# A three-engine attention pipeline: which probability tiles VectorE turns and which TensorE turns, and a batch loop written out

## The edit

Within a window, the tiles that VectorE turns go from steps 0, 1, 4, 5 to steps 0, 2, 4, 6 (head 0 of every query tile), and those that TensorE turns from steps 2, 3, 6, 7 to steps 1, 3, 5, 7 (head 1). The moved tiles go over DRAM in two halves (query tiles 0-1, then 2-3), each sent in one transfer of 1 KB rows and fetched in four, where before all four tiles went together in four transfers of 2 KB rows each way. The fetched first half has two buffers, the second one. The value product stays at step 5, as two groups of 16 matmuls. The output projection goes from steps 0-3 of window 1 and `psV` to steps 2, 3, 4, 6 and `psA`, and the work behind it (residual, statistics, normalising) three steps later. Three of the value projections change step. The loop over a layer's batches is unrolled on all engines, so no register holds the previous batch any more. Raw weights land in other buffers.

```diff
-        prob_t = sb("prob_t", [P, 3, T, 2, P])
-        blocks = sb("blocks", [P, 2, 4, T, 2, 2, Q])
-        moved = sb("moved", [P, 4, T, 2, 2, Q])
+        prob_t = sb("prob_t", [P, 2, T, T, P])
+        blocks = sb("blocks", [P, 2, 4, T, 2, Q])
+        moved = sb("moved", [P, 3, 4, T, 2, Q])
...
-        v_bank = (psA, psB, psA, psA, psA, psB, psA, psB)
-        v_at = {(0, 6): 4, (2, 2): 5, (2, 4): 6, (5, 2): 7}
+        v_bank = (psA, psB, psA, psA, psA, psB, psB, psB)
+        v_at = {(0, 6): 4, (1, 5): 5, (2, 2): 6, (2, 5): 7}
...
-        MOVES, TURNS = (0, 1, 4, 5), (2, 3, 6, 7)
+        MOVES, TURNS = (0, 2, 4, 6), (1, 3, 5, 7)
+        PV_AT = {5: (0, 1)}
+        out_at = {(1, 2): 0, (1, 3): 1, (1, 4): 2, (1, 6): 3}
...
@@ sync
-                def move_blocks(w):
+                def send(w, g):
                     sp.wait_ge(s_blk, blk_count)
+                    sp.dma_start(crossing[w % 2, g].rearrange("b p x -> p b x"),
+                                 blocks[:, g].rearrange("p b c t i -> p b (c t i)")).then_inc(s_sent[g], 16)
+                    sp.reg_add(blk_count, blk_count, 2)
+                def fetch(w, g):
+                    if g == 1:
+                        sp.wait_ge(s_pv, pv_count)
+                    sp.wait_ge(s_sent[g], sent_count)
                     for b in range(4):
...
+                    def window(w):
+                        send(w, 0)
+                        fetch(w, 0)
+                        send(w, 1)
+                        send_rec(w)
+                        fetch(w, 1)
+                        spread_rec(w)
...
@@ scalar
-            act.activation(prob_t[:, 2 if s >= 4 else w % 2, :, s % 2, :],
+            act.activation(prob_t[:, w % 2, :, s // 2, :],
                            psT.rearrange("p (c q) -> p c q", c=T), ACT.Copy).then_inc(s_ca, 1)
...
@@ tensor
-                def prob_v(it, w):
+                def prob_v(it, w, g):
                     p = (w - 1) % HP
...
+                    pe.wait_ge(s_ca, it * NB + 4 * w + (1 if g or not w else -1))
+                    pe.wait_ge(s_mov[g], (it * HP + w) * 64 + 1)
+                    for n in range(T):
+                        for h, r in enumerate(halves):
+                            c = slice(p % 4 * P + h * DH, p % 4 * P + (h + 1) * DH)
+                            left = v_tok[:, p // 4, n, c]
+                            if h == 1:
+                                to = psV[r, g * 2 * P:(g + 1) * 2 * P].rearrange("p (t q) -> p t q", t=2)
+                                right = prob_t[:, p % 2, n, 2 * g:2 * g + 2, :]
+                            else:
+                                to = psV[r, g * 2 * P:(g + 1) * 2 * P].rearrange("p (t a i) -> p a t i", t=2, a=4)
+                                right = moved[:, 2 if g else p % 2, :, n]
+                            mm = pe.matmul(to, left, right, start=(n == 0), stop=(n == T - 1))
                     mm.then_inc(s_pv, 1)
...
-                    with pe.Fori(0, B - 1) as b:
-                        batch(l * B + b, True)
-                    batch(l * B + B - 1, False)
+                    for b in range(B):
+                        batch(l * B + b, b + 1 < B)
```

More of the change, by code:

```diff
@@ L358, in transformer @@
         pos = z_feat
-        qk_raw = blocks[:, 0].rearrange("p b c h t i -> p (b c h t i)")
-        v_raw = prob_t[:, 0].rearrange("p c h q -> p (c h q)")
+        qk_raw = v_tok[:, 0].rearrange("p t n -> p (t n)")
+        v_raw = prob_t[:, 0, 0:2].rearrange("p c t q -> p (c t q)")
         rec_out = nc.dram_tensor("rec_out", (2, 2 * T, 4, Q), F32, kind="Internal").ap()
-        crossing = nc.dram_tensor("crossing", (2, 4, P, 4 * P), F32, kind="Internal").ap()
+        crossing = nc.dram_tensor("crossing", (2, 2, 4, P, 2 * P), F32, kind="Internal").ap()
         w_raw = (qk_raw[:, 0:H * DH], qk_raw[:, H * DH:], v_raw)
@@ L397, in transformer @@
         s_T, s_ca, s_init = sem("probT"), sem("copied_act"), sem("zeroed")
-        s_blk, s_mov = sem("blocks"), [sem(f"moved{b}") for b in range(4)]
-        s_sent = [sem(f"sent{b}") for b in range(4)]
+        s_blk = sem("blocks")
+        s_sent, s_mov = [sem(f"sent{g}") for g in range(2)], [sem(f"moved{g}") for g in range(2)]
         s_pos = sem("pos")
@@ L473, in early_pool @@
         def early_pool(pool):
-            for t in (vu_pad[:], v_tok[:], h_tok[:, B * T:, :]):
+            for t in (vu_pad[:], v_tok[:, 1], h_tok[:, B * T:, :]):
                 pool.memset(t, 0.0).then_inc(s_zero, 1)
@@ L499, in load_tail, with send_rec @@
                         load_rows(sp, l)
-                def move_blocks(w):
+                def send(w, g):
                     sp.wait_ge(s_blk, blk_count)
-                    for b in range(4):
[L505 to L518, removed]
+                    sp.dma_start(crossing[w % 2, g].rearrange("b p x -> p b x"),
[5 more added lines that the diff above has]
+                    sp.wait_ge(s_sent[g], sent_count)
+                    for b in range(4):
+                        sp.dma_start(moved[b * Q:(b + 1) * Q, 2 if g else w % 2].rearrange("p a c t i -> p a (c t i)"),
+                                     crossing[w % 2, g, b].rearrange("(a j) x -> j a x", a=4))\
+                          .then_inc(s_mov[g], 16)
+                    if g == 1:
+                        sp.reg_add(pv_count, pv_count, 2)
+                        sp.reg_add(sent_count, sent_count, 16)
+                def send_rec(w):
                     sp.wait_ge(s_rect, rect_count)
@@ L523, in spread_rec @@
                     sp.reg_add(rect_count, rect_count, 1)
+                def spread_rec(w):
                     sp.wait_ge(s_rsent, rsent_count)
@@ L531, in layer @@
                 def layer(l, last):
+                    def window(w):
[5 more added lines that the diff above has]
+                        spread_rec(w)
                     for w in range(HP):
-                        move_blocks(w)
-                        spread_rec(w)
+                        window(w)
                         load_tail(l, w)
[L536 to L539, removed]
+                    for w in range(HP * (B - 2)):
+                        window(w % HP)
                     for w in range(HP):
@@ L545, in layer @@
                             load_pos(sp)
+                            sp.wait_ge(s_pv, (l + 1) * B * HP * 2 - 4)
                             load_qk(sp, l + 1)
-                        move_blocks(w)
-                        spread_rec(w)
+                        window(w)
                     if not last:
-                        sp.wait_ge(s_pv, (l + 1) * B * HP + 1)
+                        sp.wait_ge(s_pv, (l + 1) * B * HP * 2 + 2)
                         load_v(sp, l + 1)
@@ L557, in _ @@
                 sp.reg_mov(rsent_count, 64)
[L558 to L562, removed]
+                sp.reg_mov(blk_count, 2)
+                sp.reg_mov(pv_count, 4)
+                sp.reg_mov(sent_count, 17)
+                for g in range(2):
+                    sp.sem_inc(s_mov[g], 1)
+                    sp.sem_inc(s_sent[g], 1)
                 with sp.Fori(0, L - 1) as l:
@@ L616, in residual, with batch @@
                     pool.tensor_copy(h_tok[:, bass.ts(slot, T), :], y[:]).then_inc(s_res, 1)
-                def batch(it, more):
+                def batch(it, slot, more):
                     for w in range(HP):
@@ L621, in batch @@
                             k_low(it, w + 1)
-                        if w == 1:
+                        if w == 2:
                             root(it * 2 + 1)
-                        if w == 2:
                             pool.wait_ge(s_w, tail_weights(it))
@@ L629, in batch @@
                             scale_rows(pool, it * 2 + 2, 2, 3, s_hn)
-                            residual(pool.snap(prev, min_val=0, max_val=B))
+                            residual(slot)
                 with pool.Fori(0, L) as l:
@@ L641, in _ @@
                     k_low(l * B, 0)
-                    with pool.Fori(0, B - 1) as b:
-                        batch(l * B + b, True)
-                        pool.reg_mov(prev, b)
-                    batch(l * B + B - 1, False)
+                    for b in range(B):
+                        batch(l * B + b, b - 1 if b else pool.snap(prev, min_val=0, max_val=B), b + 1 < B)
                     pool.reg_mov(prev, B - 1)
@@ L691, in relu, with batch @@
                         .then_inc(s_f1c, 1)
-                def batch(it, follower):
+                def batch(it, slot, follower):
                     more = follower is not None
@@ L712, in batch @@
                             if n == T:
-                                act.wait_ge(s_pv, it * HP + 2)
+                                act.wait_ge(s_pv, it * HP * 2 + 4)
                             v_out(it, n, v_bank[n])
@@ L721, in batch @@
                             ht_turns.wait()
```

(73 more changed lines are left out.)

4 lines of the change are left out of this document (2 added, 2 removed).

## The computation

```
L, H, D, DH, DF = 4, 16, 128, 64, 512        # x: (4, 512, 128) float32
for i in range(L):
    q, k, val = split(h @ W_qkv[i])           # 16 heads of 64
    kr = (r @ W_r[i])                         # positions
    AC = einsum("bqhd,bkhd->bhqk", q + u, k)
    BD = einsum("bqhd,khd->bhqk", q + v, kr)
    prob = softmax((AC + BD) / sqrt(DH))
    vec = einsum("bhqk,bkhd->bqhd", prob, val)
    h = layer_norm(h + vec @ W_o[i], ln1_g[i], ln1_b[i])
    h = layer_norm(relu(h @ W_ff1[i] + b_ff1[i]) @ W_ff2[i] + b_ff2[i], ln2_g[i], ln2_b[i])
```

## Baseline

| what | before |
|---|---|
| median of 3 runs | 2505.3 us (2497.87 to 2509.86) |
| profiled execution | 2509.47 us, span 2507.7 us |
| TensorE (PE) busy | 2174.7 us, 87% |
| VectorE (DVE) busy | 1564.0 us, 62% |
| ScalarE (ACT) busy | 1455.3 us, 58% |
| GpSimd (POOL) busy | 358.4 us, 14% |
| DMA, share of 16 engines | 47.4%, 327.04 MB |
| mean granted TensorE clock | 0.96 |

### One profiled run, no edit

The page is one execution under the profiler, slowest core; times in us unless marked ns, Lnnn a source line. Parts: engine busy times, 40 slices in busy tenths (PEclk is TensorE's granted clock), DMA queues, the critical chain, the costliest instruction groups (busy, mean ns, idle before and its releaser), DMA issues. The chain is left out here.

```text
span 2507.7 us, 47921 instructions
## 1 busy us (share of the span) xinstructions
PE 2174.7 (87%) x14040; PEld 1427.2 (57%) x14040; DVE 1564.0 (62%) x4291; ACT 1455.3 (58%) x3188; POOL 358.4 (14%) x294
## 2 busy tenths in 40 slices
PE   5988888988989898979888898978888889867998
PEld 2655555654555555645555555535555556546997
DVE  6666667665666666656766667656657666654125
ACT  4666656665665656656656566556656566624452
POOL 4111111111111111111101011121111110102000
PEclk9999989999999999999999999999999899988999
DMA  3565545553554545563655555554555455560000
GB/s 79 156 166 143 158 116 156 147 161 109 160 163 141 142 133 151 152 177 88 166 145 152 134 148 154 148 157 119 161 147 158 121 147 152 152 173 2 0 0 17
DMA packets 262008, 329.22 MB, mean 131 GB/s; under 512 B 39464, under 2 KB 126896, under 8 KB 261296
## 3 DMA queue, kind: packets, MB, share of 16 engines
q1 hardware_dynamic: 261808, 327.04, 47.4%
HBM read 191.15 MB, written 135.79 MB: 130 GB/s over the span
## 5 line engine op out<-in xcount | busy, mean ns | idle before, releaser
L808 DVE CUSTOM_DVE_ANT_0 prob<-bank,kr_bias 128x512 f32<-128x512 f32 x1024 | 681.6, 674 | 600.4 <-PE bank L1017 585.0
L674 ACT ACTIVATE prob<-prob,neg_max 128x512 f32<-128x512 f32 x1024 | 737.8, 721 | 360.0 <-DVE neg_max L808 358.3
L681 ACT ACTIVATE prob_t<-bank 128x512 f32<-128x512 f32 x512 | 300.3, 586 | 428.2 <-PE bank L1017 428.2
L1017 PE MATMUL bank<-ident,prob 128*128 128x128 f32 x2048 | 345.8, 293 | 173.8 <-ACT prob_t L681 173.8
L1017 PEld LDWEIGHTS bank<-ident,prob 128*128 128x128 f32 x2048 | 222.5, 144 | 365.2 <-ACT prob_t L681 269.6
L817 DVE STREAM_TRANSPOSE blocks<-prob 128x512 f32<-128x512 f32 x512 | 357.8, 699 | 36.1 <-issue 36.1
L605 POOL TENSOR_TENSOR k_lo<-k_sum,k_hi 128x512 fp32r<-128x512 f32 x128 | 163.4, 1277 | 1456.6 <-DVE k_hi L796 1456.6
L1007 PE MATMUL bank<-k_hi,q_hi 64*128 64x512 f32 x1024 | 262.4, 509 | 30.4 <-DVE neg_max L808 30.4
L1045 PE MATMUL bank<-prob_t,v_tok 128*64 128x256 f32 x2064 | 270.1, 407 | 19.7 <-ACT v_tok L669 15.7
L1045 PE MATMUL bank<-moved,v_tok 128*64 128x256 f32 x2064 | 246.6, 381 | 3.1 <-DMA moved<-crossing 3.1
L1045 PEld LDWEIGHTS bank<-prob_t,v_tok 128*64 128x64 f32 x2064 | 146.0, 146 | 137.9 <-issue 53.0
(11 more groups left out here) (174 smaller groups left out, 2793.3 us busy)
## 6 DMA issues: line engine op xcount, KB each, us to landing
crossing<-blocks SPq DMA_DIRECT2D x512, 256.0 KB, 2.5
moved<-crossing SPq DMA_DIRECT2D x512, 256.0 KB, 4.5
rec_row<-rec_out SPq DMA_DIRECT2D x256, 128.0 KB, 3.0
rec_out<-rec_t SPq DMA_DIRECT2D x512, 1.0 KB
blocks<-in_L_attn_W_qkv SPq DMA_DIRECT2D x4, 1024.0 KB, 7.2
o_w<-in_L_attn_W_o SPq DMA_DIRECT2D x5, 512.0 KB, 4.3
f_w<-in_L_attn_W_ff SPq DMA_DIRECT2D x10, 256.0 KB, 3.1
kr_feat<-in_L_attn_W_r SPq DMA_DIRECT2D x4, 512.0 KB, 3.9
```

What stands on the lines that cost most here:

```text
L674: act.activation(prob[:, j % N_PROB, :], prob[:, j % N_PROB, :], ACT.Exp, scale=-1.0, bias=neg_max[:, j % N_PROB:j % N_PROB + 1], accum_ou ...
L681: act.activation(prob_t[:, 2 if s >= 4 else w % 2, :, s % 2, :], psT.rearrange("p (c q) -> p c q", c=T), ACT.Copy).then_inc(s_ca, 1)
L808: dve.tensor_tensor_reduce(prob[:, j % N_PROB, :], psS[j % N_SC][:], kr_bias[:, 2 * (w % HP) + a, :], -SCALE, 3e38, ALU.add, ALU.min, neg_ ...
L1017: mm = pe.transpose(psT[:, n * P:(n + 1) * P], prob[:, j % N_PROB, n * P:(n + 1) * P], ident[:])
```

## On the chip

Slower: a run takes 0.73% more time than it did.

The changed kernel took 2518.54 us (median of 5 runs, 2513.89 to 2523.89) against 2499.21 us before (median of 5). The ratio is 1.0073, 95% interval 1.0041 to 1.0105: slower by 0.7%, where 6% faster was forecast. Its profiled execution took 2523.04 us, with a span of 2520.9 us.

A forecast was written before the change was run, and what follows sets the result against it. The prediction took TensorE to bound the attention windows. From 2505 us it subtracted 115 us for the transpose wait and 35 us for the written-out loop, giving 2355 us, range 2300 to 2430.

The forecast's parts named there:

- 35 us for the loop: Batch loop: straight code removes the back edges, 4.85 us each, eight making 39 us, of which 35 us were taken.
- 115 us for the tile order: Attention windows: a score block between any two transposes wins about 115 of TensorE's 173.8 us waiting for ScalarE's copy.
- an echo that goes with the copy: Attention windows: VectorE's 585.0 us of waiting for transposes merely echoes TensorE's wait, as probability buffers come free with them.
- VectorE and ScalarE have a third to spare: Attention windows: TensorE is busy 87% of the span, while VectorE and ScalarE have a third to spare.
- The output projection now waits for q_lo in window 1.: Window 1: this wait is one reason the rest of the 173.8 us returns; no size of its own.
- the other 59 of the 173.8 us: Windows: the part not won, as VectorE and ScalarE come near 80% and the output projection waits for q_lo.
- kept each engine's work as it was: All engines: the amount of work stays the same, with four tiles turned by each, 32 value matmuls, same bytes.
- The moved tiles' trip over DRAM costs nothing if it lands in time.: DRAM trip: smaller rows cost nothing if the fetched half lands before step 5 of the next window.
- the rival that it lands 1.5 us too late in every window: Second fetch late in 128 windows: 192 us lost against 150 won, about 2547 us; slower had chance 0.06.
- The layer's start, which the prediction called untouched: Layer's start: the prediction said the change leaves it and the experts untouched.

## Looking back

### Why the prediction was wrong

**The main cause.** VectorE makes q_lo, the low part of the next window's queries, once in every window, and TensorE's scores need it. In the kernel before TensorE never waited for it, in the changed kernel 105 us. Two things did this, and they ate more than the 54 us that the written-out loop gave. First, the change also moved the output projection and the residual's norm (the tail) to later steps, and that cost 3.6% (89 us): with that part alone put back, the changed kernel took 2441.35 us, 0.9716 of the kernel before, instead of 1.0073. Second, the new order of the tiles was worth little while the value product stayed in one uninterrupted visit of TensorE: the windows were closed into a loop through that visit and VectorE's list up to q_lo. With the product in two visits, at steps 3 and 5, and nothing else altered, the changed kernel took 2348.07 us, 0.9348 of the kernel before.

**The balance.** Each figure is the step from one measured ratio to the next. The loop over batches written out in the kernel before: 1 to 0.9786, 54 us faster. Then the new tile order with the halves over DRAM, the new buffers and the moved value projections: 0.9786 to 0.9716, 17 us faster; these two kernels ran side by side, at 2456.21 and 2441.35 us, and every run of the second was faster than every run of the first. Then the moved tail: 0.9716 to 1.0073, 89 us slower. The sum is +18 us, the measured result. The forecast had 35 us for the loop, 115 us for the tile order, and for the tail no term of its own.

**TensorE bounds the windows, so 115 of its 173.8 us of waiting for the transpose copy are won as time.** This is the step that failed. The wait did shrink by 104 us, to 69.7. But the time did not follow, because idle time of the busiest engine is only worth the distance to the next thing that would have stopped it, and that stood close by. In the changed kernel TensorE waited 78.9 us (score blocks) and 26.2 us (output projection) for q_lo. The tile order without the moved tail shows it alone, against the kernel before with its loop written out: the wait for the copy fell from 170.6 to 75.1 us, a wait of 56.2 us for q_lo came up, TensorE's whole idle time fell by 32.9 us, and its busy time rose by 18.3 us, with 174.0 us at the lower clock against 119.5. That leaves 15 us of the 115. Nor was VectorE's 585.0 us of waiting for TensorE's transposes an echo that goes with the copy: in the changed kernel it waited 557.7 us for score blocks instead. One round of the loop through the value product, first from the timeline of TensorE in the changed kernel, then from that of VectorE (start, length, what, idle before it and what ended that):

```profile
194.51 0.51 PE L1016 MATMUL bank<-k_hi,q_hi 64*128 64x512 f32 x2 [0.93 <-DVE q_lo L796]
...
196.96 0.43 PE L1049 MATMUL bank<-moved,v_tok 128*64 128x256 f32 x1
...
201.04 0.50 PE L1016 MATMUL bank<-k_hi,q_hi 64*128 64x512 f32 x2
...
208.75 2.02 PE L1056 MATMUL bank<-o_w,attn 128*128 128x128 f32 x16 [1.58 <-DVE q_lo L796]
```

```profile
202.23 0.69 DVE L818 CUSTOM_DVE_ANT_0 prob<-bank,kr_bias 128x512 f32<-128x512 f32 x1 [4.20 <-PE bank L1016]
...
207.70 0.74 DVE L796 SCALAR_TENSOR_TENSOR q_lo<-bank,rec_and_consts,q_hi 128x512 fp32r<-128x512 f32 x1
```

TensorE starts a score block when q_lo is there (194.51), issues the whole value product (196.96 to 201.0), and only then the score block (201.04) that VectorE has been without for 4.20 us. VectorE then has 6.2 us of its list to do, bias, reciprocals, normalising, block transposes, k, up to the end of the next q_lo (202.23 to 208.44), and TensorE waits for that. A round is 14.07 us here and 13.6 us in the plainest windows, against 14.3 to 14.8 us before the change. Neither engine is busy all the time, and neither can be said to be the bound; the loop is. One more VectorE operation of 0.7 us in each window showed it: between the value product and q_lo (step 0) it cost 86 us, just ahead of the time in which VectorE runs dry (step 6) nothing (ratios 1.0415 and 1.0022, against 1.0073 without it). "VectorE and ScalarE have a third to spare" was true of their sums and false of that stretch.

**The output projection now waits for q_lo in window 1.** The prediction named this wait, but only among what keeps the other 59 of the 173.8 us; the norm that moved along was not in it. Together they were the largest single cost, 89 us. The projection waits because it now writes psA, the bank from which VectorE makes q_lo. In the projection's window TensorE waits 1.58 us for q_lo as above; in the next, the residual's statistics and variances stand ahead of q_lo in VectorE's list and TensorE waits 2.38 us. Moving only the norm behind q_lo took the changed kernel from 1.0073 to 0.9851, 55 us. Up to 14 us of the 55 was a collision: the 128x4 operation that finishes the variances took 1.06 us from 229.26 us on, while GpSimd's k_lo ran from 229.01 to 230.29 us, and 0.17 us where the two did not meet; the two met in all 16 batches of the changed kernel. The Trainium skill says in "SBUF — State Buffer", section "Who interferes with whom", that VectorE and GpSimd share a port pair under an exclusive lock that such an operation can need, and that the later comer waits for the other to end. The trace agrees: both end within 0.04 us of each other.

**The two costs overlap.** In the kernel with the value product in two visits the variances still stand ahead of q_lo and still take 1.06 us, yet TensorE waits for q_lo before score blocks 8.1 us in all, and the interval from k_lo of window 3 to that of window 4 took 14.2 us, less than the 15.5 us with the tail put back. So the norm's place held TensorE up far longer while the value product was one visit. The projection's wait stayed (26.3 us), and with it the interval 2 to 3 (22.8 us, against 20.9 with the tail put back). The product in two visits and the tail put back were not run together, so it is not shown what both would give.

**The clock was left out of the sum.** The prediction kept each engine's work as it was. The number of operations did stay, but TensorE's busy time rose by 32.3 us. The new waits are short, 1.6 and 2.4 us, but TensorE often ran at 0.50 of its clock behind them, and the same value matmul took 0.63 instead of 0.38 us. In all it ran 242.3 us at the lower level against 170.7 us; 105.8 us of that lie between k_lo of window 3 and that of window 4, in all 16 batches, where the kernel before has 37.5 us in 9 of them. The Trainium skill names the two levels, 1.2 and 2.4 GHz, in "TensorE: Matmul & The Clock Gate", Part 1; the trace shows no other, apart from stretches that hold a switch. Where the waits went away the clock came back, to 78.5 us at the lower level with the value product in two visits and none of it between windows 3 and 4, so a wait there cost more than its length.

**Writing out the loop gives 35 us.** Right, and sized low: with only the loop written out the kernel before became 54 us faster (interval 39 to 68, from the ratio's). VectorE's pauses at the eight back edges, 36.1 us in all, are gone, and with them slow matmuls behind them (119.5 us at the lower clock against 170.7); the straight code brought VectorE only 1.8 us of waits of its own.

**The moved tiles' trip over DRAM costs nothing if it lands in time.** Right, and the rival that it lands 1.5 us too late in every window, about 2547 us, did not happen. TensorE's value matmuls waited 3.5 us in all for the moved tiles. The halves in 1 KB rows even took a smaller share of the DMA engines, 42.3% against 47.4%.

**Left open.** The layer's start, which the prediction called untouched, got longer. From the last k_lo (GpSimd's one operation of each window) of a layer to the first of the next it takes 54.1 to 54.5 us in the changed kernel and 51.5 to 52.5 us before, some 7 us in all. It stayed with the tail put back (53.7 to 55.0 us) and is absent from the kernel before with its loop written out (52.1 to 53.0 us), so it goes with the new buffers for raw weights, the halves or the tile order; none of these was tried alone.

### What to carry to other kernels

Before idle time of the busiest engine is booked as gain, follow the loop that the shortened wait lies in: which engine waits next, for what, and how much later. Where two in-order engines feed each other and one of them has a long uninterrupted visit, try splitting the visit first: here that gave 181 us with everything else left in place, and TensorE then waited 8.1 instead of 78.9 us for q_lo before score blocks, although the norm still stood where it had cost 55 us. An operation put ahead of the value that the other engine waits for cost nearly its full length here (86 us for 128 times 0.7 us), and one put into the time in which VectorE ran dry cost nothing, so the step at which auxiliary work stands is a cost of its own and has to be priced like the main change.

### What the runs showed of the hardware

TensorE's clock can fall behind a wait of 1.6 to 2.4 us. In the changed kernel the lower level set in during the wait of 2.38 us in window 2 or right behind it in all 16 batches (about 232 to 238.6 us in the stretch shown). The wait of about 1.6 us before the output projection had the lower level behind it in 9 of 16: there the interval 2 to 3 took 24.0 to 24.3 us, elsewhere 22.3 to 22.6 us, with the same work. A 128x4 VectorE operation can take six times its time beside a GpSimd operation (1.06 us against 0.17). And a hardware loop's back edge on five engines cost VectorE 3.5 to 5.3 us, 36.1 us for the eight in this kernel, with a further cost behind it.
